# A graph network with attention on one core: order of the first loads, counts behind all edge features, biases split by GpSimd

## What was changed

The edge features come in five pieces, the first two of 2 slices each in place of one of 4. x stands behind both, the small tensors move from ScalarE's queue to SyncE's behind the next piece, and all edge features stand ahead of the first group of weights. GpSimd splits the biases and issues the nine copies to `brow`, in place of VectorE and SyncE. TensorE warms up with 24 products in place of 42, takes 12 slices ahead of the transposes of x and 4 behind them, and counts last.

```diff
--- before.py
+++ after.py
@@ -20,7 +20,8 @@
 HC = C // 2
 HF = D // 2
 ET = E // 128
-EF_LOADS = (0, 4, 8, 12, ET)
+EF_LOADS = (0, 2, 4, 8, 12, ET)
+EF_PARTS = len(EF_LOADS) - 1
 NH0, DH0 = 8, 96
 NH1, DH1 = 12, 64
 QG = HF // DH0
@@ -28,7 +29,7 @@
 NG = NH1 // ZG
 Z_BANKS, T_BANKS = (6, 7, 0), (4, 5, 6)
 EPS = 1e-5
-WARM, REST = 42, 24
+WARM, REST = 24, 24
 SCALE = DH0 ** -0.5
 SLOPE = 0.2
 MASKED = -1e30
@@ -194,7 +195,7 @@
         in_brow = [sem(f"in_brow{i}") for i in range(3)]
-        in_ef = [sem(f"in_ef{i}") for i in range(4)]
+        in_ef = [sem(f"in_ef{i}") for i in range(EF_PARTS)]
         in_slot = [sem(f"in_slot{i}") for i in range(SLOTS)]
         hi_ready, lo_ready, job_used = sem("hi_ready"), sem("lo_ready"), sem("job_used")
         pool_step = sem("pool_step")
@@ -261,24 +262,20 @@
                     sp.wait_ge(lo_ready, 2 * (g - SLOTS) + 2)
                 sp.dma_start(ring[:, g % SLOTS, :, :], wstream[g]).then_inc(in_slot[g % SLOTS], 16)
 
-            sp.dma_start(idx_sb[:], idx).then_inc(in_idx, 16)
-            for i in range(4):
+            def load_edges(i):
                 es = slice(EF_LOADS[i], EF_LOADS[i + 1])
                 sp.dma_start(ef_sb[:, es, :], ef[:, es, :]).then_inc(in_ef[i], 16)
-                if i == 0:
-                    sp.dma_start(x_sb[:], x).then_inc(in_x, 16)
-                if i == 2:
-                    load(0)
-            for g in range(1, G_N):
+
+            sp.dma_start(idx_sb[:], idx).then_inc(in_idx, 16)
+            load_edges(0)
+            load_edges(1)
+            sp.dma_start(x_sb[:], x).then_inc(in_x, 16)
+            load_edges(2)
+            sp.dma_start(small[:], small_in).then_inc(in_small, 16)
+            load_edges(3)
+            load_edges(4)
+            for g in range(G_N):
                 load(g)
-            sp.wait_ge(bias_split, 1)
-            r = 0
-            for i, rows in enumerate(((L + 1) * C, (L + 1) * C, L * C)):
-
-                for p in range(3):
-                    sp.dma_start(brow[32 * i + p:32 * i + p + 1, 0:rows * 128].rearrange("o (r n) -> o r n", n=128),
-                                 bias_p[r:r + rows, p, :]).then_inc(in_brow[i], 16)
-                r += rows
             sp.dma_start(we_sb[:], we).then_inc(in_we, 16)
             for g in range(G_N, GROUPS):
                 load(g)
@@ -314,6 +311,23 @@
                 nc.gpsimd.affine_select(out=sel[:], in_=sel[:], compare_op=ALU.not_equal, fill=1.0, base=-32 * part,
                                         pattern=[[-1, 2 * NH1]], channel_multiplier=1).then_inc(sel_ready, 1)
 
+            pool.wait_ge(in_bias, 16)
+            nc.gpsimd.tensor_copy(bias_p[:, 0, :], bias_sb[:]).then_inc(bias_split, 1)
+            pool.wait_ge(bias_split, 1)
+            nc.gpsimd.tensor_tensor(bias_r[:, 0, :], bias_sb[:], bias_p[:, 0, :], ALU.subtract).then_inc(bias_split, 1)
+            pool.wait_ge(bias_split, 2)
+            nc.gpsimd.tensor_copy(bias_p[:, 1, :], bias_r[:, 0, :]).then_inc(bias_split, 1)
+            pool.wait_ge(bias_split, 3)
+            nc.gpsimd.tensor_tensor(bias_p[:, 2, :], bias_r[:, 0, :], bias_p[:, 1, :], ALU.subtract).then_inc(bias_split, 1)
+            pool.wait_ge(bias_split, 4)
+            r = 0
+            for i, rows in enumerate(((L + 1) * C, (L + 1) * C, L * C)):
+
+                for p in range(3):
+                    pool.dma_start(brow[32 * i + p:32 * i + p + 1, 0:rows * 128].rearrange("o (r n) -> o r n", n=128),
+                                   bias_p[r:r + rows, p, :]).then_inc(in_brow[i], 16)
+                r += rows
+
             def attention_constants():
 
                 pool.wait_ge(in_small, 16)
@@ -502,16 +516,15 @@
                 products(bank, j, [aggT_hi[:, k, :] for k in ks], [aggT_lo[:, k, :] for k in ks],
                          (agg_lo_ready, 2 * l + part + 1), stop=part == 1)
 
-            edge_features(range(0, ET // 2))
+            edge_features(range(0, ET - 4))
             pe.wait_ge(consts, 3)
             xhat_turn(0)
-            edge_features(range(ET // 2, ET - 4))
+            edge_features(range(ET - 4, ET)).then_inc(ef_psum, 1)
 
             pe.wait_ge(onehot_b, 2)
             for j in range(ET):
                 mm = pe.matmul(banks[6][:, 0:128], oh_srcb[:, j, :], oh_dstb[:, j, :], start=j == 0, stop=j == ET - 1)
             mm.then_inc(count_psum, 1)
-            edge_features(range(ET - 4, ET)).then_inc(ef_psum, 1)
             nodes_product(0, 0)
 
             for l in range(L):
@@ -719,7 +732,6 @@
         @block.scalar
         def _(act):
             act.dma_start(bias_sb[:], biases).then_inc(in_bias, 16)
-            act.dma_start(small[:], small_in).then_inc(in_small, 16)
 
             def std_of(n):
                 act.wait_ge(stats_ready, n + 1)
@@ -766,7 +778,7 @@
             act.wait_ge(consts, 3)
 
             nc.scalar.activation(spare[:], eps[:], ACT.Sqrt)
-            act.wait_ge(onehot_f, 4)
+            act.wait_ge(onehot_f, EF_PARTS)
             std_of(0)
             nc.scalar.copy(oh_dstb[:], oh_dst[:]).then_inc(onehot_b, 1)
             turned_relus(0)
@@ -920,12 +932,6 @@
                     ins.then_inc(onehot_f, 1)
 
 
-            dve.wait_ge(in_bias, 16)
-            link(V.tensor_copy(bias_p[:, 0, :], bias_sb[:]))
-            link(V.tensor_tensor(bias_r[:, 0, :], bias_sb[:], bias_p[:, 0, :], ALU.subtract))
-            link(V.tensor_copy(bias_p[:, 1, :], bias_r[:, 0, :]))
-            V.tensor_tensor(bias_p[:, 2, :], bias_r[:, 0, :], bias_p[:, 1, :], ALU.subtract).then_inc(bias_split, 1)
-
             def stats_half(half, src):
                 return V.bn_stats(stats[:, half, :], src)
```

## What the kernel has to compute

```python
h = relu(layernorm(x))
nodes = h @ Wn.T + bn
edge_proj = edge_features @ We.T + be
for l in range(3):
    msgs = nodes[src] + nodes[dst] + edge_proj
    agg = segment_sum(msgs, dst)
    h = relu(layernorm(concat([nodes, agg]) @ W1[l].T + b1[l]) * ln_g[l] + ln_b[l])
    nodes = h @ W2[l].T + b2[l] + nodes
# then qkv, softmax attention with 8 heads, Wo, and a graph attention with 12 heads
```

## Baseline

| what | value |
|---|---|
| time, median of 3 runs | 166.14 us (166.04 to 166.19) |
| profiled execution: its own time / its span | 166.68 us / 164.9 us |
| busy in the span: TensorE / VectorE / ScalarE / GpSimd | 152.8 / 137.7 / 109.1 / 22.3 us |
| granted TensorE clock, mean | 0.996 |
| bytes moved, mean rate | 37.13 MB, 225 GB/s |

### Its profile

One profiled execution on the slowest core, in us unless ns is written; L12 is line 12 of the kernel. 1 busy time (PEld: TensorE's weight loads), 2 busy tenths in 40 slices (PEclk: granted clock), 3 DMA queues, 4 the chain that ended last, 5 costly groups with the idle time before them and its releaser, 6 DMA issues.

```text
span 164.9 us, 2707 instructions
## 1 busy us (share of the span) xinstructions
PE 152.8 (93%) x1017; PEld 136.9 (83%) x1017; DVE 137.7 (84%) x218; ACT 109.1 (66%) x181; POOL 22.3 (14%) x31
## 2 busy tenths in 40 slices
PE   6699999999989999989999989989999999979990
PEld 6598898998869899869899869878989969966780
DVE  3786697999889999979999988997969976583974
ACT  3059533895594896595798587686594987337870
POOL 6000000079000043000035000340000000000023
PEclk9999999999999999999999999999999999999998
DMA  4999999999999998847888960089700000000002
GB/s 92 342 416 389 334 425 427 427 415 427 420 425 420 420 367 309 364 185 286 286 286 286 326 250 0 0 191 233 155 0 0 2 4 0 0 0 4 0 0 95
DMA packets 5826, 37.13 MB, mean 225 GB/s; under 512 B 1044, under 2 KB 1622, under 8 KB 2390
## 3 DMA queue, kind: packets, MB, share of 16 engines
q1 hardware_dynamic: 5593, 36.77, 60.0%
q10 hardware_dynamic: 221, 0.20, 0.5%
HBM read 36.52 MB, written 0.39 MB: 224 GB/s over the span
## 4 chain that ended last, share of the span: by engine, by line
PE 67%; DVE 18%; DMA 7%; ACT 3%; issue 2%; SPq 2%; DVEq 0%; ACTq 0%
PE bank L373 15%; PE bank L370 15%; PE bank L379 14%; DMA shared<-ef 7%; DVE w_lo L979 7%; DVE xhat L940 3%; PE bank L360 2%; PE bank L603 2%; PE bank L599 2%; PE bank L607 2%; PE bank L495 2%; DVE stats L930 1%; PE bank L400 1%; PE bank L417 1%; PE bank L406 1%
## 5 line engine op out<-in xcount | busy, mean ns | idle before, releaser
L979 DVE TENSOR_TENSOR w_lo<-ring,w_hi 128x1152 fp32r<-128x1152 f32 x52 | 75.1, 1479 | 3.4 <-ACT w_hi L763 3.2
L763 ACT CAST w_hi<-ring 128x1152 fp32r<-128x1152 f32 x52 | 58.9, 1158 | 9.8 <-PE bank L379 6.0
L331 POOL TENSOR_TENSOR aggT_lo<-xhat,aggT_hi 128x384 fp32r<-128x384 f32 x6 | 11.4, 1918 | 70.6 <-ACT aggT_hi L755 70.6
L370 PE MATMUL bank<-w_hi,aggT_hi 128*128 128x384 f32 x84 | 19.9, 344 | 0.0
L373 PE MATMUL bank<-w_lo,aggT_hi 128*128 128x384 f32 x84 | 19.6, 341 | 0.3 <-DVE w_lo L979 0.2
L379 PE MATMUL bank<-w_hi,aggT_lo 128*128 128x384 f32 x84 | 18.9, 340 | 0.0
L370 PE MATMUL bank<-w_hi,nodesT_hi 128*128 128x384 f32 x72 | 17.8, 355 | 0.0
L373 PE MATMUL bank<-w_lo,nodesT_hi 128*128 128x384 f32 x72 | 16.6, 338 | 0.8 <-DVE w_lo L979 0.8
L379 PE MATMUL bank<-w_hi,nodesT_lo 128*128 128x384 f32 x72 | 16.4, 335 | 0.0
L373 PEld LDWEIGHTS bank<-w_lo,aggT_hi 128*128 128x128 f32 x84 | 14.8, 188 | 1.5 <-DVE w_lo L979 1.5
L370 PEld LDWEIGHTS bank<-w_hi,aggT_hi 128*128 128x128 f32 x84 | 14.6, 188 | 0.6 <-ACT aggT_hi L736 0.5
(11 more groups left out here) (150 smaller groups left out, 225.1 us busy)
## 6 DMA issues: line engine op xcount, KB each, us to landing
ring<-wstream SPq DMA_DIRECT2D x26, 1152.0 KB, 9.9
ring<-wo SPq DMA_DIRECT2D x1, 2304.0 KB, 13.9
shared<-ef SPq DMA_DIRECT2D x4, 512.0 KB, 8.0
we_sb<-we SPq DMA_DIRECT2D x1, 768.0 KB, 6.6
x_sb<-x SPq DMA_DIRECT2D x1, 384.0 KB, 6.7
out<-ring SPq DMA_DIRECT2D x3, 128.0 KB, 1.7
small<-small_in ACTq DMA_DIRECT2D x1, 161.0 KB, 6.1
brow<-bias_p SPq DMA_DIRECT2D x6, 6.0 KB
```

The source lines that it names most:

```text
L331: nc.gpsimd.tensor_tensor(aggT_lo[:, cs, :], agg[:, cs, :], aggT_hi[:, cs, :].bitcast(F32), ALU.subtract).then_inc(agg_lo_ready, 1)
L370: pe.matmul(bank[:, 0:HF], his[i], w_hi[:, js, i, :], start=start and i == 0, stop=False)
L763: nc.scalar.copy(w_hi[:, j % JSLOTS, :, :], ring[:, g % SLOTS, part * JU:(part + 1) * JU, :]).then_inc(hi_ready, 1)
L979: V.tensor_tensor(w_lo[:, j % JSLOTS, :, :], ring[:, g % SLOTS, part * JU:(part + 1) * JU, :], w_hi[:, j % JSLOTS, :, :].bitcast(F32), ALU ...
```

## Expected

Bound by computation from 15 us, with TensorE's own work before the first weight passes replacing the transfer; low parts at 17.6 us plus 2.63 and 0.52 us give 20.75 us, 1.2 us later, shaded to 1.1: 167.2 us, range 166.2 to 168.2.

## On the chip

The edit cost 1.0% of the run time.

| | kernel before | changed kernel |
|---|---|---|
| time, median | 166.16 us (166.04 to 166.22) | 167.93 us |
| ratio, 95% interval | | 1.0104 (1.0085 to 1.0123) |
| profiled execution: time / span | 166.68 / 164.9 us | 167.90 / 165.7 us |
| time less span | 1.8 us | 2.2 us |

What follows compares the result with a forecast made beforehand.

Steps and rivals of the forecast that it cites:

- Low parts held back by the counts: VectorE, before the first weight passes: it copies the counts first, so the first low part starts at 17.6 us, not 15.43 us.
- TensorE's work: TensorE from the second quarter at 9.3 us: three quarters of 2.02 us, transposes 0.82 us, counts 1.06 us, until 17.2 us.
- The shift of this pass: End of the second low pass: 20.75 us, 1.2 us later than before, with the loss shaded to 1.1 us.
- The nine copies leave the queue of the loads, which saves nothing: Queue of the loads: without the nine copies the third weights come over 1 us earlier, which saves nothing.
- Nothing behind 20 us gives the delay back: After the second low pass: nothing recovers the 1.2 us, as TensorE is full to 28 us.
- The other side: Start: second quarter by about 8 us, low parts near 16.2 us, kernel 165.6 us; chance of faster 0.14.
- the clock: TensorE: a clock falling after the shorter warming would make the kernel slower still; no size given, chance of slower overall 0.71.

## Looking back

### Why the prediction was nearly right, and what it missed

The forecast was 167.2 us, range 166.2 to 168.2 us; measured were 167.93 us against 166.16 us. Direction and size hold, the way only in part. The forecast put the whole loss, 1.1 us, to work that now stands ahead of the first weight passes. GpSimd's copies and 0.4 us outside the span, both at nothing in it, made about half of the measured loss, and the rest came by another wait than the one it named. That the number lies in the range is in part luck. In what follows, a low part is VectorE's `w_lo`, and the second low pass is TensorE's second pass with one; in the five traces without a stall the span ends 145.3 to 145.4 us behind it.

- **The main cause, 1.3 of the 1.77 us: the first weight passes come later.** In the changed kernel's trace the first weights, now issued behind all edge features, land at 15.66 us and ScalarE rounds them from 15.69 us; the first low part starts at 16.87 us instead of 15.43 us, and the second low pass ends at 20.35 us instead of 19.53 us (the trace of the kernel before is 0.5 us longer than the median of its executions, hence 0.8 us in the traces and 1.3 us in the medians). The other 0.4 us lie outside the span. Taken apart by whole kernels: everything of the change but GpSimd's copies costs 0.54% or 0.9 us (1.0028 to 1.0079), and the copies add 0.5% or 0.8 us to it (1.0104 against 1.0054), of which 0.4 us are those outside the span. Moved alone in the kernel before, the copies cost 0.39% or 0.65 us (1.0021 to 1.0056), all of it inside.
- **Which part of the rest costs the 0.9 us is argued, not shown.** With the orders of loads, transposes and counts put back, the copies kept and the later loads held, the kernel was 0.47% or 0.8 us faster than with the changed orders, but the intervals overlap (1.0050 to 1.0091 against 1.0068 to 1.0168). The one trace of the kernel with the copies back on SyncE ends the second low pass at 19.50 us, no later than before. In one trace the later transposes of x alone account for 0.46 us.
- **Low parts held back by the counts, from 15.43 us to 17.6 us: right kind, wrong end of the wait.** They started at 16.87 us. The counts were copied by 16.43 us; the last to come was ScalarE's rounding, because the first weights had landed only at 15.66 us. With the copies back on SyncE they landed at 14.2 us, and then it was the counts that released the low part, at 16.03 us. ScalarE is a third limit: with counts and weights both early it still rounded only at 15.33 us, as the transposes of x stood behind 12 slices. The forecast followed TensorE and VectorE and left ScalarE out.
- **TensorE's work: mis-sized.** It was put at 9.3 to 17.2 us and ran from 8.89 to 16.1 us. Four slices cost 1.94 us in a row (3.88 us for eight), not the 2.02 us of a group that stands alone, transposes and counts together 1.4 us and not 1.9 us, and the second quarter came 0.4 us earlier. From the start of the first low part to the end of the second low pass it took 3.5 us, not 3.15 us. The shift of this pass was put at 1.2 us and shaded to 1.1 us; the traces show 0.8 us.
- **"The nine copies leave the queue of the loads, which saves nothing": the step that failed.** These are the small copies of the split biases. The step counted only SyncE's time to issue. The copies did not vanish, they moved to a queue that is served beside the loads: in the changed kernel the first weights took 10.8 us from issue to landing, and 9.3 us with the copies back on SyncE (10.1 us in a second such kernel); in the kernel before with GpSimd's copies the last edge features were waited for until 16.03 us instead of 15.42 us. Loads crowding in on the freed queue are not the reason: held back, the first weights still took 11.3 us.
- **Nothing behind 20 us gives the delay back: right.** The 0.8 us at the second low pass of the two traces are the 0.8 us between their spans.
- **0.4 us outside the span were not foreseen, and their cause stays open.** They are there in the five kernels in which GpSimd both splits the biases and copies (2.15 to 2.23 us in every execution), and not where it does only one of the two (1.75 to 1.86 us), nor with 24 more instructions in GpSimd's program and no copies.
- The other side, 165.6 us by pieces that arrive by 8 us, did not come: the piece that was put there was waited for until 8.89 us. Nor did the clock fall in the changed kernel: in its trace the granted clock is 1.00 from its first record at 9.0 us to 162 us, and the means of its undisturbed executions are 0.991 to 0.999.

### What to carry to other kernels

Before moving work from behind a wait to in front of it, name for the first instruction that follows all engines that feed it. Here the transfer let the first low part start at 16.87 us; ScalarE, done with its work on x at 15.4 us, would by an estimate from the same trace have let it start near 16.5 us, and the counts at 16.4 us: within half a microsecond of one another, and all of them later than before. Then look at what the delayed instruction feeds: with the copies back on SyncE the first low part was 0.6 us late and the pass behind it was not late at all. Small transfers that seem in the way of a queue may be best left behind the large ones: on a queue of their own they were served among them here, at 0.65 us, and a large transfer is only as early as the slowest of its 16 parts. A median of spans from many executions is worth more than one trace where the parts at stake are under 1 us.

### What the runs showed of the hardware besides

**A stall of 4 us at one place.** Where TensorE waits for GpSimd's first subtraction of the first layer, GpSimd's pair of subtractions took 4.07 us in the kernel before and 8.00 us in the run with the first weights and the counts ahead. First the kernel before (with one of VectorE's subtractions beside them), then that run:

```profile
34.11 4.07 POOL L331 TENSOR_TENSOR aggT_lo<-xhat,aggT_hi 128x384 fp32r<-128x384 f32 x2 [30.06 <-ACT aggT_hi L755]
35.13 2.17 DVE L979 TENSOR_TENSOR w_lo<-ring,w_hi 128x1152 fp32r<-128x1152 f32 x1
```

```profile
34.33 6.42 DVE L984 TENSOR_TENSOR w_lo<-ring,w_hi 128x1152 fp32r<-128x1152 f32 x5
...
34.58 8.00 POOL L345 TENSOR_TENSOR aggT_lo<-xhat,aggT_hi 128x384 fp32r<-128x384 f32 x2 [23.60 <-ACT aggT_hi L766]
...
41.66 0.79 PE L393 MATMUL bank<-w_hi,aggT_lo 128*128 128x384 f32 x3 [3.40 <-POOL aggT_lo L345]
```

In the stall VectorE ran five subtractions of 1.35 us without a gap, and GpSimd's first ended only behind them, after 7.0 us. In the five traces without it the two engines take turns: VectorE's second subtraction takes 2.17 us, and GpSimd's first is done after 2.0 us. In all nine traces GpSimd's first starts 0.24 to 0.25 us behind VectorE's, so the start does not tell which of the two will happen; what does is open. The Trainium skill has a rule for it (SBUF — State Buffer, SBUF: two separate sides): a VectorE instruction with both inputs in SBUF contends with what GpSimd reads there, and the one that comes second waits for the whole instruction. The turns fit it; that GpSimd got no turn between five instructions it does not tell, and no run here took one of the two away.

The stall has a second part. TensorE idles 3.4 us in it, and in all four traces the granted clock then falls to the lower of its two levels, 1.2 instead of 2.4 GHz. In the kernel with the copies back on SyncE (stretch, length, busy times, then the clock, 0.50):

```profile
42.20:45.50 3.30, 3.30 (x12) 3.30 (x11) 1.92 (x2) 1.85 (x2) 0.39 (x2) 0.50 1.03 433
```

Three products of a weight pass take 1.16 us there and 0.68 us ahead of the stall.

**TensorE's clock ahead of the first transposes.** With 24 warming products TensorE stands idle again before the edge work. In the run with the counts ahead it idled from 7.07 to 8.90 us, and the granted clock behind that was at the lower level, 1.2 GHz, until 12.4 us, and back at 2.4 GHz then. Windows of that kernel:

```profile
4.50:7.10 2.60, 2.57 (x16) 2.38 (x16) 2.31 (x10) 0.00 (x0) 2.15 (x5) 1.00 1.02 353
9.10:12.40 3.30, 3.30 (x17) 3.30 (x17) 3.22 (x18) 1.30 (x1) 1.90 (x4) 0.50 1.03 382
12.50:14.20 1.70, 1.70 (x18) 1.70 (x17) 0.00 (x0) 0.00 (x0) 0.00 (x0) 1.00 0.99 394
```

The eight slices took 5.44 us instead of the 3.88 us of the changed kernel. In the run with 24 memsets they took 5.39 us behind an idle time of 0.93 us; that trace's records of the clock begin only at 12.7 us, so the 1.00 given for the time ahead of that says nothing. The idle time just ahead does not settle it: with the later loads held back TensorE idled 2.4 us there, longer than in either, and the eight slices took 3.94 us at 1.00. With 42 products the fall was not seen in the two traces taken; no run changed the warming alone, so that the shorter warming is the reason is not shown.
